# Attention stage: block transposes on VectorE read PSUM, 32 sum columns per head, ten strips computed and six put together

## The edit

The sums of a conv are laid out as 32 columns per head and output row, so that a unit's 128 partitions hold 4 heads by 32 pixels; VectorE multiplies them by the reciprocals in PSUM, in place, and its 32x32 block transpose reads them there and writes `oTs`. TensorE's transposes of that stage, ScalarE's copies of them and the tile `on` go. The sums have a ring of three bank pairs instead of two. One maximum per partition stands for the maxima of the strips, so that two strips have the same product on the rows they share. Ten strips are turned and multiplied (three on VectorE, seven on GpSimd); for each of the other six ScalarE copies the upper 64 partitions from the lower half of the next strip, and a DMA from SBUF to SBUF fills the lower 64 from the upper half of the strip before. Semaphores are merged and banks renumbered. The core of the diff:

```diff
+        CV_RING = 3
         BD = B * DH
         HH = HEADS // 2
-        BK_CV, BK_T, BK_O = 0, 4, 6
-        BK_V = (0, 2, 4, 4)
+        BK_O = 6
+        BK_CV = (4, 0, 2)
+        BK_V = (0, 2, 7)
+        TURNED = (0, 1, 3, 5, 7, 8, 9, 11, 13, 15)
+        COPIED = (2, 4, 6, 10, 12, 14)
...
+        smax = sb0("smax", [P, 1])
+        es = sb0("es", [P, HR, W])
...
-        POOL_STRIPS = (2, 5, 7, 9, 11, 13, 15)
-        U_BY = [(u_pool, 2 + 2 * sum(p < s for p in POOL_STRIPS)) if s in POOL_STRIPS else
-                (u_dve, 1 + sum(p not in POOL_STRIPS for p in range(2, s))) for s in range(STRIPS)]
+        POOL_STRIPS = (5, 7, 8, 9, 11, 13, 15)
...
+        def low_landed(eng, s):
+
+            j = COPIED.index(s)
+            eng.wait_ge(u_low[j % 2], 16 * (j // 2 + 1))
+
+        def u_made(eng, s, hh):
+
+            if s < 2:
+                eng.wait_ge(u_first, hh + 1)
+            elif s == 3:
+                eng.wait_ge(u_dve, hh + 1)
+            elif s in POOL_STRIPS:
+                eng.wait_ge(u_pool, 2 * POOL_STRIPS.index(s) + hh + 1)
+            else:
+                eng.wait_ge(u_up, 2 * COPIED.index(s) + hh + 1)
+                low_landed(eng, s)
 
         def u_free(eng, s):
 
             if s >= U_RING:
                 eng.wait_ge(cv_full, 2 * ((s - U_RING) // 2) + 2)
+                if s - U_RING + 1 in COPIED:
+                    low_landed(eng, s - U_RING + 1)
...
+            def copied(s, hh):
+
+                u_made(eng, s + 1, hh)
+                if hh == 0:
+                    u_free(eng, s)
+                heads = slice(hh * HH, (hh + 1) * HH)
+                S.activation(ue[64:128, s % U_RING, heads, :], ue[0:64, (s + 1) % U_RING, heads, :],
+                             ACT.Copy).then_inc(u_up, 1)
             for q in range(QUADS):
                 evac_values(0, q)
-            for k in range(2):
-                eng.wait_ge(es_in, k + 1)
-                S.activation(es[:, :, 2 * k:2 * k + 2, :], es[:, :, 2 * k:2 * k + 2, :], ACT.Exp).then_inc(es_ready, 1)
+            eng.wait_ge(smax_ready, 1)
+            S.activation(es[:, :, :], simp[:, :, :], ACT.Exp, bias=smax[:, 0:1]).then_inc(es_ready, 1)
...
             evac_turned(2)
-            evac_turned(3)
             for i in range(UNITS):
-                eng.wait_ge(oT_ps, i + 1)
-                if i >= ON_RING:
-                    eng.wait_ge(wo_ps, i - ON_RING + 1)
-                S.activation(oTs[:, i % ON_RING, :, :].rearrange("p b n -> p (b n)"),
-                             PS[:, BK_T:BK_T + 2, :].rearrange("p k n -> p (k n)"), ACT.Copy).then_inc(oTs_ready, 1)
+                s = 2 * (i // 2 + 1)
+                if s in COPIED:
+                    copied(s, i % 2)
...
+            den = PS[:, BK_O, :].rearrange("p (h f k r b) -> p h f k r b", h=2, f=2, k=HS, r=2)
+            for hh in range(2):
+                for r in range(2):
+                    for c in range(HH):
+                        ins = E.matmul(den[32 * c:32 * c + 32, hh, :, :, r, :], taps[:, hh * HH + c, r, :],
+                                       eT[:, :, :, :, hh * HH + c].rearrange("p k f b -> p f k b"),
+                                       start=True, stop=True, tile_position=(0, 32 * c))
...
-                if blk == 0:
-                    eng.wait_ge(u_first, hh + 1)
+                bank = BK_CV[i % CV_RING]
+                if i >= CV_RING:
+                    eng.wait_ge(oTs_ready, i - CV_RING + 1)
+                elif i == 0:
+                    eng.wait_ge(v_ready, 2)
                 else:
-                    for s in (2 * blk, 2 * blk + 1):
-                        made_by, count = U_BY[s]
-                        if s in POOL_STRIPS:
-                            eng.wait_ge(made_by, count - 1 + hh)
-                        elif hh == 0:
-                            eng.wait_ge(made_by, count)
-                if i >= 2:
-                    eng.wait_ge(on_ready, i - 1)
-                else:
-                    eng.wait_ge(vT_ready, i + 1)
-                for h in range(HH):
-                    for e in range(2):
-                        ins = E.matmul(PS[64 * e:64 * e + 64, BK_CV + 2 * (i % 2) + h // 2, (h % 2) * BD:(h % 2 + 1) * BD],
-                                       taps[:, hh * HH + h, :, :], ue[:, (2 * blk + e) % U_RING, hh * HH + h, :],
-                                       start=True, stop=True)
+                    eng.wait_ge(vT_ready, i)
+                for e in (1, 0):
+                    u_made(eng, 2 * blk + e, hh)
+                    for r in range(2):
+                        for c in range(HH):
+                            ins = E.matmul(PS[32 * c:32 * c + 32, bank + e, r * BD:(r + 1) * BD],
+                                           taps[:, hh * HH + c, r, :], ue[:, (2 * blk + e) % U_RING, hh * HH + c, :],
+                                           start=True, stop=True, tile_position=(0, 32 * c))
                 ins.then_inc(cv_full, 1)
-
-            def turn(i):
-
-                eng.wait_ge(on_ready, i + 1)
-                if i >= 1:
-                    eng.wait_ge(oTs_ready, i)
-                else:
-                    eng.wait_ge(vT_ready, 4)
-                for b in range(B):
-                    ins = E.transpose(PS[:, BK_T + b // 4, (b % 4) * P:(b % 4 + 1) * P], on[:, i % ON_RING, b, :], K["ident"])
-                ins.then_inc(oT_ps, 1)
 
             def project(i):
 
@@ -841,13 +850,14 @@
                     eng.wait_ge(x1_done, blk - 1)
                 if i == 0:
                     eng.wait_ge(den_ready, 1)
-                o4 = oTs[:, i % ON_RING, :, :].rearrange("p (g two) n -> p g two n", two=2)
+                if i == 2:
+                    eng.wait_ge(vT_ready, 3)
+                o4 = oTs[:, i % ON_RING, :, :, :].rearrange("p x (g two) w -> p g two x w", two=2)
...
-            dve_link(eng, V.tensor_reduce(pmax[:, :], simp[:, :, :].rearrange("p (k r) w -> p k (r w)", r=2), axis=AXX, op=ALU.max))
-            dve_link(eng, V.tensor_tensor(smax[:, :], pmax[:, 0:HS], pmax[:, 1:HS + 1], ALU.max))
-            dve_link(eng, V.tensor_scalar(smax[:, :], smax[:, :], -HEADROOM, None, ALU.add))
-            for k in range(2):
-                V.tensor_tensor(es[:, :, 2 * k:2 * k + 2, :].rearrange("p k r w -> p k (r w)"),
-                                simp[:, 2 * k:2 * k + 2 * HS, :].rearrange("p (k r) w -> p k (r w)", r=2),
-                                smax[:, :].unsqueeze(2).broadcast_to([P, HS, 2 * W]), ALU.subtract).then_inc(es_in, 1)
...
+            dve_link(eng, V.tensor_reduce(smax[:, :], simp[:, :, :].rearrange("p r w -> p (r w)"), axis=AXX, op=ALU.max))
+            V.tensor_scalar(smax[:, :], smax[:, :], -1.0, HEADROOM, ALU.mult, ALU.add).then_inc(smax_ready, 1)
+
+            def conv_sums(i):
+
+                a = BK_CV[i % CV_RING]
+                return PS[:, a:a + 2, :].rearrange("p k n -> p (k n)")
 
             def normal(i):
 
@@ -902,13 +903,17 @@
                 hf, k = blk // (TILES // 2), blk % (TILES // 2)
                 eng.wait_ge(rdT_ready, blk + 1)
                 eng.wait_ge(cv_full, i + 1)
+                r = rdT[:, hh, hf, k, :, :].rearrange("p x b -> p (x b)")
+                sums = conv_sums(i).rearrange("p (x d) -> p x d", d=DH)
+                V.tensor_tensor(sums, sums, r.unsqueeze(2).broadcast_to([P, 4 * B, DH]), ALU.mult).then_inc(on_ready, 1)
+
+            def turn(i):
+
+                eng.wait_ge(on_ready, i + 1)
                 if i >= ON_RING:
-                    eng.wait_ge(oT_ps, i - ON_RING + 1)
-                r = rdT[:, hh * HH:(hh + 1) * HH, k, hf, :]
-                V.tensor_tensor(on[:, i % ON_RING, :, :].rearrange("p b (h d) -> p h b d", d=DH),
-                                PS[:, BK_CV + 2 * (i % 2):BK_CV + 2 * (i % 2) + 2, :].rearrange("p k n -> p (k n)")
-                                .rearrange("p (h b d) -> p h b d", h=HH, d=DH),
-                                r.unsqueeze(3).broadcast_to([P, HH, B, DH]), ALU.mult).then_inc(on_ready, 1)
+                    eng.wait_ge(wo_ps, i - ON_RING + 1)
+                V.transpose(oTs[:, i % ON_RING, :, :, :].rearrange("p x b w -> p (x b w)"),
+                            conv_sums(i)).then_inc(oTs_ready, 1)
 
             def added(blk):
...
             for hh in range(2):
-                for s in range(2):
+                for s in (1, 0):
                     v_waits(eng, s)
-                    ins = V.tensor_tensor(*weighted(s, slice(hh * HH, (hh + 1) * HH)), ALU.mult)
+                    ins = V.tensor_tensor(*weighted(s, hh), ALU.mult)
                 ins.then_inc(u_first, 1)
-            weight(3)
+            V.tensor_tensor(*weighted(3, 0), ALU.mult).then_inc(u_dve, 1)
             V.memset(w1[:, :, :], 0.0).then_inc(wb_zero, 1)
             eng.wait_ge(den_ready, 1)
             inverse(0)
             for i in range(UNITS):
                 blk, hh = i // 2, i % 2
                 normal(i)
```

(166 more changed lines are left out.)

1 line of the change is left out of this document (removed).

## The computation

```python
kv = jnp.einsum('cd,bdxy->bcxy', w_kv, x)
k, v = (kv[:, :DIM_HEAD], kv[:, DIM_HEAD:])
sim = jnp.einsum('hld,bdxy->bhlxy', queries * scale, k)
mask_value = -jnp.finfo(sim.dtype).max
sim_u = _unfold(sim, mask_value, H, W)
sim_u = sim_u + rel_pos_bias
attn = jax.nn.softmax(sim_u, axis=3)
v_u = _unfold(v, 0.0, H, W)
out = jnp.einsum('bhljxy,bdjxy->blhdxy', attn, v_u)
out = out.reshape(b, NUM_Q, HEADS * DIM_HEAD, H, W)
out = jnp.einsum('oc,blcxy->bloxy', w_out, out)
```

## The kernel as it stood

| | |
|---|---|
| median of 3 runs | 210.68 us (210.12 to 211.93) |
| the profiled execution | 211.96 us |
| its span on the slowest core, core 0 | 210.2 us (cores: 206.0 to 210.2) |
| TensorE busy over the span | 182.4 us (87%) |
| VectorE busy | 153.6 us (73%) |
| ScalarE busy | 101.6 us (48%) |
| GpSimd busy | 92.5 us (44%) |
| first conv to last conv | 31.10 to 87.79 us of the span |

### One profiled run, no edit

How to read it: one execution, slowest core, us unless ns; L and a number is a source line. 1 busy time by engine, 2 the same in 40 slices (tenths; PEclk the granted TensorE clock), 3 DMA queues, 4 the chain that set the end, 5 groups by cost and what they waited for, 6 DMA issues and landing times. The chain is left out here.

```text
span 210.2 us, 3149 instructions; the slowest of 8 cores (206.0 to 210.2 us)
## 1 busy us (share of the span) xinstructions
PE 182.4 (87%) x1229; PEld 107.4 (51%) x1229; DVE 153.6 (73%) x233; ACT 101.6 (48%) x164; POOL 92.5 (44%) x52
## 2 busy tenths in 40 slices
PE   2599999999999999999999998986646565999994
PEld 0056576556556566567754652354323333545572
DVE  2266699989897895545675339999999999983611
ACT  2002873336866124463422769987574745911320
POOL 1000009999999952011100180277666676720000
PEclk9999999999999999999999999999999999999999
DMA  6990000000000000000002001410000000000002
GB/s 187 251 294 22 0 0 3 2 0 3 2 0 3 0 0 0 3 0 3 0 5 100 0 0 25 100 28 0 0 2 0 0 3 2 0 0 0 0 3 50
DMA packets 2495, 5.73 MB, mean 27 GB/s; under 512 B 432, under 2 KB 944, under 8 KB 2480
## 3 DMA queue, kind: packets, MB, share of 16 engines
q1 hardware_dynamic: 2320, 5.39, 9.1%
q10 hardware_dynamic: 160, 0.13, 0.2%
HBM read 4.47 MB, written 0.26 MB: 23 GB/s over the span
## 5 line engine op out<-in xcount | busy, mean ns | idle before, releaser
L663 POOL TENSOR_TENSOR ue<-eT,vT 128x1024 f32<-128x1024 f32 x14 | 39.4, 2849 | 29.6 <-DVE ue L928 29.6
L1659 POOL TENSOR_TENSOR hc<-hS,cs 128x1024 f32<-128x1024 f32 (+1 forms) x17 | 35.6, 2097 | 23.0 <-ACT cs L1581 10.5
L1649 DVE TENSOR_TENSOR_SCAN hS<-da,PS 128x1024 f32<-128x1024 f32 x16 | 36.6, 2286 | 1.5
L820 PE MATMUL PS<-ue,taps 128*64 128x256 f32 x256 | 31.2, 386 | 0.0
L713 ACT ACTIVATE oTs<-PS 128x1024 f32<-128x1024 f32 x16 | 16.4, 1025 | 29.6 <-PE PS L833 29.6
L1456 PE MATMUL PS<-cst,hc 128*128 128x128 f32 x104 | 14.2, 279 | 15.5 <-POOL hc L1659 15.5
L908 DVE TENSOR_TENSOR on<-PS,rdT 128x1024 f32<-128x1024 f32 x16 | 19.5, 1222 | 9.0 <-PE PS L820 7.0
L1581 ACT ACTIVATE cs<-PS 128x1024 f32<-128x1024 f32 x15 | 15.3, 1023 | 14.4 <-PE PS L1450 14.4
L1456 PEld LDWEIGHTS PS<-cst,hc 128*128 128x128 f32 x104 | 11.2, 140 | 21.5 <-POOL hc L1659 21.5
L820 PEld LDWEIGHTS PS<-ue,taps 128*64 128x64 f32 x256 | 17.0, 136 | 9.6 <-issue 2.5
L833 PEld LDWEIGHTS PS<-cst,on 128*128 128x128 f32 x128 | 13.8, 140 | 12.6 <-issue 12.6
(11 more groups left out here) (316 smaller groups left out, 297.0 us busy)
## 6 DMA issues: line engine op xcount, KB each, us to landing
x<-in_x SPq DMA_DIRECT2D x4, 512.0 KB, 7.2
cst<-in_consts SPq DMA_DIRECT2D x1, 512.0 KB, 11.6
rope<-in_rope SPq DMA_DIRECT2D x1, 512.0 KB, 3.4
pb<-in_pack_b SPq DMA_DIRECT2D x1, 414.0 KB, 10.9
sel<-in_select SPq DMA_DIRECT2D x1, 288.0 KB, 11.8
taps<-in_band SPq DMA_DIRECT2D x1, 256.0 KB, 9.7
stack<-xhi SPq DMA_DIRECT2D x4, 64.0 KB, 2.0
stack<-xmid SPq DMA_DIRECT2D x4, 64.0 KB, 2.0
```

Source lines behind the costliest of these rows:

```text
L663: G.tensor_tensor(*weighted(s, slice(hh * HH, (hh + 1) * HH)), ALU.mult).then_inc(u_pool, 1)
L820: ins = E.matmul(PS[64 * e:64 * e + 64, BK_CV + 2 * (i % 2) + h // 2, (h % 2) * BD:(h % 2 + 1) * BD], taps[:, hh * HH + h, :, :], ue[:, (2 ...
L1649: V.tensor_tensor_scan(hS[:, n % RING, :], da[:, n % RING, :], banks(b_bank(n)), 0.0, ALU.mult, ALU.add).then_inc(scan_done, 1)
L1659: G.tensor_tensor(hc[:, n % HC_RING, a], hS[:, n % RING, a], cs[:, n % CS_RING, a], ALU.mult).then_inc(hc_done, 1)
```

## A guess before measuring

TensorE was taken to bound the attention stage before, at 60 us; after, VectorE narrowly, at 3.05 us a unit: 49 us for sixteen units plus about 4 makes 53, 7 us less. Predicted 203.8 us, range 200.5 to 209.0.

## On the chip

Faster: a run takes 4.1% less time than it did.

The changed kernel takes 202.26 us (201.82 to 203.23, 4 runs) against 210.88 us (210.12 to 211.93, 4 runs) before: a ratio of 0.959, 95% interval 0.954 to 0.965, or 8.6 us less. The ratios here compare fast runs alone, so they need not be the quotient of the two medians beside them. From the page of the changed kernel: its span, the busy times (with their share of the span and the number of instructions), and the busy tenths of each engine in 40 slices of 5 us.

What follows compares the result with a forecast made beforehand.

Steps and rivals of the forecast that it cites:

- TensorE bounds the stage at about 3.8 us a unit: Attention stage before the change: conv, project and turn follow without a gap on TensorE, about 60 us for 16 units.
- Conv keeps its time with half the columns and twice the matmuls: TensorE's conv in the changed attention stage: four column groups side by side instead of two, leaving TensorE about 3.0 us a unit.
- The block transpose from PSUM costs about as much as the multiplication, 1.22 us: VectorE's 16 new block transposes: each taken as long as its other pass over 1,024 columns of PSUM, 1.22 us.
- The stated way to a slower kernel: VectorE's block transpose from PSUM at half speed, 2.4 us: 4.25 us a unit, 72 us with the rest, kernel about 223 us.
- VectorE becomes the limit at 3.05 us a unit, and the copied strips make the room: Changed attention stage: VectorE loses six strip products, gains 16 block transposes and narrowly becomes the limit, 49 us for sixteen units.
- About 4 us of other VectorE work on top: Attention stage: the second half of strip 3 and the statistics in the loop add about 4 us to the 49.
- The gain is 7 us, and it passes to the end: Attention stage takes 53 us against 60; the 7 us gained reach the end, as the second layer waits for all of x.
- GpSimd's seven strips still take 39.4 us: GpSimd's strip products run from 31 to 71 us, the last wanted near 77, so they should hide.
- Late transfers cost only some of the gain: SBUF-to-SBUF transfers for the copied strips: landing late would cost only some of the gain; no size given.

## Review

### Why the prediction was right, and what it missed

The main cause of the 8.6 us: TensorE's own time set the pace of the attention stage, and the change took its transposes away: a block of two units (a unit is two strips by four heads) took 7.53 us before and takes 5.99 us now. With transposes that nobody reads put back on TensorE in the changed kernel, and nothing else altered, the kernel took 211.03 us, as before the change (a ratio of 1.0012).

- **TensorE bounds the stage at about 3.8 us a unit.** Right. The blocks of two units were 7.53 us apart in the steady part before, and with six products taken off VectorE alone they still were 7.52 (one was 8.17): 210.61 us, no gain, with 24.4 us of VectorE waiting for conv.
- **Conv keeps its time with half the columns and twice the matmuls.** Right: 1.93 us a unit against 1.95.
- **The block transpose from PSUM costs about as much as the multiplication, 1.22 us.** Right: 1.250 us against 1.218. The Trainium skill's page "Vector Engine (DVE) Microarchitecture Reference", section 3.8 on the reshape front-end, says that the transpose mode sustains one element per cycle per lane; the trace is in line with it, with the two passes over 1,024 columns within 3% of each other. The stated way to a slower kernel, a transpose of 2.4 us, did not come. What it would have cost is nearly shown: with each transpose made twice the kernel took 219.94 us, where the prediction's sum for that case gave about 223.
- **VectorE becomes the limit at 3.05 us a unit, and the copied strips make the room.** Right, and as narrowly as forecast: VectorE takes 5.99 us a block, 3.0 a unit, and TensorE's conv and project need 2.87 us a unit where nothing holds them (three units from 34.45 to 43.07 us on the core whose input came at the same moment in both profiles). Both halves are needed. With the transposes on VectorE and all 16 products made as before (six of them from a neighbour's values, which left out some of TensorE's and ScalarE's work), blocks with a product of VectorE took 8.2 to 9.8 us and the kernel 218.14 us, slower than before the change.
- **About 4 us of other VectorE work on top.** Near: the second half of strip 3 took 1.8 us, and the statistics in the loop lengthen one block from 5.99 to 8.81 us, 4.6 us together.
- **The gain is 7 us, and it passes to the end.** That it passes on was right: on the core whose input came at the same moment the last block of x was ready 8.80 us earlier, and the span fell by 8.5. The size was a little off, and the term that was missing is the end of the stage. The sum counted 16 units on either side, so that the last block saved no more than any other, 1.54 us (7.53 less 5.99). But before, the last block came 6.13 us after the seventh, behind TensorE's last transposes, ScalarE's copy of them and one more projection; now it comes 2.64 us after it. That is 3.49 of the 8.80 us. The six intervals from the first block to the seventh gave 5.86, and the start took back 0.55.
- **GpSimd's seven strips still take 39.4 us.** This step failed: they take 29.0, at 2.10 us for an instruction in place of 2.85. Their form and number are unchanged; what left are most of VectorE's strip products beside them. With the products taken off VectorE alone they took 2.11 us, and with VectorE making them again 2.55. The Trainium skill's "GPSIMD Engine Reference", section 1 (Specifications), says that GpSimd shares its SBUF interfaces with VectorE and is contended by VectorE instructions with two SBUF inputs. The products are of that kind; the multiplication of PSUM and the transpose are not, and the trace agrees. It cost the prediction nothing, because GpSimd was not on the path: in the changed kernel it was done with its strips at 59.6 us, and the first conv that needs the last of them began at 68.4. At 39.4 us from the same start, 29.2, they would have ended at 68.6 at the earliest (an estimate): the room of nearly 9 us that they had was not in the sum.
- **Late transfers cost only some of the gain.** Right, and little: the six transfers of 512 KB landed in 4.2 us (median), and conv waited for one of them once, for 0.8 us on the slowest core.

### What to carry to other kernels

When two engines are nearly as full as one another, taking work off the one that does not set the pace buys nothing, and moving work onto it from the other buys less than nothing: here fewer products for VectorE alone gave 210.6 us, TensorE's transposes moved to VectorE alone 218.1, and both 202.3, against 210.9 before. Write down what one step of the loop costs on each engine, move work until the longest is short, and look at what the end of the loop does as well as at its pace. To test which engine set the pace, put its old load back as work that nobody reads; if the old time returns, that was it.

### What the runs showed of the hardware that was not expected

The granted clock of TensorE fell in the changed kernel, behind a place where the engine had not been idle before. Engine busy times and granted clock (PEclk, 1.00 is 2.4 GHz) in two stretches of core 2, the first of which is TensorE's wait for a transpose that VectorE's statistics had delayed:

```profile
core 2: us, PE busy (x) PEld busy (x) DVE busy (x) ACT busy (x) POOL busy (x), PEclk, DMA share, GB/s
...
70.30:73.30 3.00, 0.01 (x2) 0.01 (x2) 2.93 (x8) 2.40 (x4) 1.04 (x1) 1.00 0.00 0
74.30:77.90 3.60, 3.60 (x36) 1.46 (x36) 3.53 (x5) 0.32 (x1) 1.04 (x1) 0.53 0.02 5
```

TensorE did next to nothing for 3.0 us, and then its clock was 0.53, near its lower level of 1.2 GHz, through a conv that took 3.59 us in place of 1.93. It held up nothing: VectorE was busy for 3.53 of the 3.60 us, and its next addition to x came 5.99 us after the one before (75.57 to 81.56 us). An engine that is no longer the limit can afford the slower clock, as long as it stays ahead.
